# A graph layer on one core: block sums, magnitudes and z pairs of the first row group in another order and on other engines

**Profile.** How to read it: one execution, slowest core, us unless ns; L and a number is a source line. 1 busy time by engine, 2 the same in 40 slices (tenths; PEclk the granted TensorE clock), 3 DMA queues, 4 the chain that set the end, 5 groups by cost and what they waited for, 6 DMA issues and landing times.

```text
span 292.5 us, 3373 instructions
## 1 busy us (share of the span) xinstructions
PE 267.4 (91%) x1219; PEld 145.1 (50%) x1219; DVE 224.2 (77%) x492; ACT 171.6 (59%) x141; POOL 0.7 (0%) x6
## 2 busy tenths in 40 slices
PE   7798996799993999999999999999999989999950
PEld 4587883244441444555544454555444545544640
DVE  1369899999998497578987675779895479992694
ACT  0402895488887656667556966755678585516023
POOL 0000000000000000000000000000000000000000
PEclk9799999599998999999999999999999999999996
DMA  7999898088778968999876699998667997001102
GB/s 264 413 416 416 324 428 343 0 280 286 297 287 302 352 229 332 383 321 355 328 280 287 234 358 374 363 372 315 259 248 306 362 379 307 0 2 72 72 37 108
DMA packets 13696, 81.08 MB, mean 277 GB/s; under 512 B 1648, under 2 KB 2032, under 8 KB 5488
## 3 DMA queue, kind: packets, MB, share of 16 engines
q1 hardware_dynamic: 11952, 76.68, 69.1%
q10 hardware_dynamic: 1728, 4.20, 3.7%
HBM read 76.68 MB, written 4.19 MB: 276 GB/s over the span
## 4 chain that ended last, share of the span: by engine, by line
PE 53%; DVE 20%; ACT 14%; issue 6%; DMA 5%; ACTq 1%; DVEq 0%
PE q L651 38%; ACT ring L260 9%; PE aux L690 6%; DMA adj_sb<-adj_t 5%; PE q L644 3%; ACT z L279 3%; DVE rm L350 2%; DVE z L359 2%; PE q L690 2%; DVE st L385 2%; DVE ring L412 2%; DVE comb L369 2%; DVE comb L373 1%; DVE z L464 1%; PE aux L631 1%
## 5 line engine op out<-in xcount | busy, mean ns | idle before, releaser
L651 PE MATMUL q<-ring,st 128*128 128x512 fp8e3 x896 | 200.9, 384 | 9.0 <-DVE ring L417 5.0
L260 ACT ACTIVATE ring<-adj_sb,step_bias 128x2048 uint8<-128x2048 int32 x64 | 126.3, 1997 | 65.5 <-DMA adj_sb<-adj_t 46.5
L651 PEld LDWEIGHTS q<-ring,st 128*128 128x128 f16 x896 | 87.9, 99 | 116.3 <-DVE ring L417 5.8
L401 DVE TENSOR_TENSOR acc<-acc,ring 128x1024 uint16<-128x1024 uint16 x28 | 19.2, 687 | 26.4 <-ACT ring L260 26.4
L644 PE MATMUL q<-ws,scratch 128*128 128x256 f32 x128 | 30.4, 397 | 2.0 <-ACT ws L302 2.0
L412 DVE TENSOR_TENSOR ring<-ring 128x768 int32<-128x768 int32 x32 | 30.4, 950 | 0.1
L644 PEld LDWEIGHTS q<-ws,scratch 128*128 128x128 f32 x128 | 25.2, 199 | 6.3 <-ACT ws L302 2.4
L417 DVE TENSOR_TENSOR ring<-ring,neg 128x512 int32<-128x512 int32 x32 | 22.1, 692 | 3.4
L690 PE MATMUL aux<-wn,scratch 128*128 128x256 f32 x96 | 22.9, 381 | 1.1 <-DVE z L464 1.1
L690 PEld LDWEIGHTS aux<-wn,scratch 128*128 128x128 f32 x96 | 18.1, 190 | 5.4 <-DVE z L464 2.1
L410 DVE TENSOR_TENSOR acc<-acc,ring 128x1024 uint16<-128x1024 uint16 x28 | 19.1, 682 | 0.0
(11 more groups left out here) (77 smaller groups left out, 132.3 us busy)
## 6 DMA issues: line engine op xcount, KB each, us to landing
adj_sb<-adj_t SPq DMA_DIRECT2D x64, 1024.0 KB, 6.7
scratch<-x_t SPq DMA_DIRECT2D x8, 512.0 KB, 6.0
x_sb<-x_rows SPq DMA_DIRECT2D x8, 512.0 KB, 9.9
out<-z ACTq DMA_DIRECT2D x6, 512.0 KB, 2.6
out<-z ACTq DMA_DIRECT2D x3, 256.0 KB, 2.0
ring<-w_self SPq DMA_DIRECT2D x1, 512.0 KB, 3.8
ring<-w_nb SPq DMA_DIRECT2D x1, 512.0 KB, 7.2
bc<-b_comb ACTq DMA_DIRECT2D x1, 128.0 KB, 5.2
```

The costliest lines, as they stand in the source:

```text
L260: nc.scalar.activation(ring[:, v % SLOTS, k, 0:4, :], adj_sb[:, n % ADJ, :, :], ACT.Sigmoid, bias=step_bias[:], scale=STEP).then_inc(conv_ ...
L401: nc.vector.tensor_tensor(lanes, lanes, slot[:, :, 2:4, :].bitcast(U16), ALU.add).then_inc(summed, 1)
L651: last = nc.tensor.matmul(q[j][:], st[:, u, part, LEFT[j], k, :], ring[:, (U * g + u) % SLOTS, k, RIGHT[j], :].bitcast(F8), start=(u == 0 ...
```

**Starting point.**

- time, median of 3 runs: 295.18 us (295.09 to 295.31)
- the profiled execution's own time: 294.38 us
- its span: 292.5 us
- TensorE matmuls busy: 267.4 us (91%)
- VectorE busy: 224.2 us (77%)
- ScalarE busy: 171.6 us (59%)
- VectorE busy, 60 to 70 and 70 to 80 us: 9.69 and 9.69 us of 10
- TensorE busy, 50 to 60, 80 to 90 and 90 to 100 us: 7.40, 8.25 and 6.78 us of 10
- maxima of x on VectorE (L350): 8, mean 1212 ns
- drains of z on VectorE (L359): 16, mean 683 ns

**Computes.**

```python
def gnn(x, adj):                        # x 4096x256 f32, adj 4096x4096 int32 of 0 and 1
    mask = (adj > 0).astype(x.dtype)
    deg = sum(mask, axis=1, keepdims=True)
    agg = mask @ x / maximum(deg, 1.0)
    self_f = x @ W_self + b_self        # 256x256 weights
    nb_f = agg @ W_nb + b_nb
    out = concatenate([self_f, nb_f], -1) @ W_comb + b_comb
    return relu(out)
result = layernorm(x + gnn(x, adj))     # over the last axis, eps 1e-5
```

**Change tried.** The largest magnitude of each chunk of x is replaced by the sum of its absolute values, which ScalarE accumulates (`bound`) into a spare part of the adj buffer. The block sums of units 0 to 3 go to four places (`sums`): the old buffer, two ring slots that hold nothing yet, and a part of z; VectorE makes them between the first drains of z. The two high parts of the diagonal blocks are made by one instruction. Pairs 0 to 9 of z are drained as before; pairs 10 to 15 are copied by ScalarE, and the bias is added by VectorE in group 1. Pairs 13 to 15 are computed in `aux`, after units 3, 4 and 5. In group 0, unit 6 is no longer interleaved with unit 7. The order of the loads of x and of its transpose changes.

```diff
+AHEAD = 13
+ADDED = 10
...
+        def sums(u):
+            return (comb[:], early[0], early[1], late_z)[u] if u < 4 else comb[:]
...
         def z_bank(m):
-            return q[(m + 2) % 6]
+            return q[(m + 2) % 6] if m < AHEAD else aux
...
+            def bound(c):
+                act.wait_ge(x_landed[c], 16)
+                if c >= 2:
+                    act.wait_ge(bound_done, c - 1)
+                nc.scalar.activation(junk[:, c % 2, :].rearrange("p (t n) -> p t n", t=T),
+                                     x_sb[:, c % 2, T * (c // 2):T * (c // 2 + 1), :], ACT.Abs,
+                                     accum_out=rm8[:, c:c + 1]).then_inc(bound_done, 1)
+            def copy_z(m):
+                act.wait_ge(z_done, m + 1)
+                if m == AHEAD:
+                    act.wait_ge(hi_ready, 8)
+                    act.wait_ge(lo_ready, 12)
+                nc.scalar.activation(z[:, z_tile(m):z_tile(m) + 2, :], z_bank(m)[:].rearrange("p (a n) -> p a n", a=2),
+                                     ACT.Copy).then_inc(z_copied, 1)
...
-            convert(0)
-            split_hi(0)
+            bound(0)
+            bound(1)
             act.wait_ge(wn_product, 1)
             nc.scalar.activation(wn[:], q[Q6][:].rearrange("p (k n) -> p k n", k=KD), ACT.Copy).then_inc(wn_ready, 1)
-            convert(1)
+            for c in range(2, CHUNKS):
+                bound(c)
+            convert_half(0, 0)
+            split_hi(0)
+            convert_half(0, 1)
             split_hi(1)
-            convert(2)
-            split_hi(2)
-            split_hi(3)
-            convert(3)
-            for u in range(4, U):
+            copy_z(10)
+            convert_half(1, 0)
+            copy_z(11)
+            copy_z(12)
+            convert_half(1, 1)
+            for u in range(2, U):
                 split_hi(u)
                 convert(u)
+            copy_z(13)
+            convert(U)
+            copy_z(14)
+            convert(U + 1)
+            copy_z(15)
...
+            def add_bias(c):
+                dve.wait_ge(z_copied, 2 * c + 2 - ADDED)
+                at = z_tile(2 * c)
+                nc.vector.tensor_tensor(z[:, at:at + T, :], z[:, at:at + T, :],
+                                        bias[:].unsqueeze(1).to_broadcast([P, T, D]), ALU.add).then_inc(z_biased, 1)
...
-            absmax(0)
-            absmax(1)
...
-            for m in range(6):
-                drain_z(m)
-                absmax(m + 2)
-            dve.wait_ge(absmax_done, CHUNKS)
+            add_z(0)
+            combine(0)
+            add_z(1)
+            add_z(2)
+            combine(1)
+            add_z(3)
+            combine(2)
+            add_z(4)
+            combine(3)
+            add_z(5)
+            add_z(6)
+            dve.wait_ge(bound_done, CHUNKS)
             nc.vector.tensor_reduce(rm[:], rm8[:], AX.X, ALU.max).then_inc(rm_ready, 1)
-            drain_z(6)
-            combine(0)
...
-            drain_z(8)
+            add_z(8)
             dve.wait_ge(scale_ready, 1)
             split_lo(0)
-            drain_z(9)
-            combine(1)
-            drain_z(10)
+            add_z(9)
             operands(0)
-            drain_z(11)
             split_lo(1)
-            drain_z(12)
-            combine(2)
-            drain_z(13)
-            operands(1)
-            drain_z(14)
-            split_lo(2)
-            drain_z(15)
-            combine(3)
-            for u in range(2, U):
+            combine(4)
+            for u in range(1, U):
                 operands(u)
                 if u + 1 < U:
                     split_lo(u + 1)
-                if u + 2 < U:
+                if 4 <= u + 1 < U - 1:
                     combine(u + 2)
...
                         row_stats(g - 1, j)
+                        if g == 1:
+                            add_bias(5 + j)
...
-                if m >= 6:
+                if m >= AHEAD + 1:
+                    pe.wait_ge(z_copied, m - ADDED)
+                elif AHEAD > m >= 6:
                     pe.wait_ge(z_drained, m - 5)
...
-            for m in range(16):
+            for m in range(AHEAD):
                 z_pair(m)
...
             for g in range(G):
-                for u in range(U - 2 if g < G - 1 else U - 4):
+                for u in range((U - 1, U - 2, U - 2, U - 4)[g]):
                     unit(g, u)
+                    if g == 0 and 3 <= u <= 5:
+                        z_pair(AHEAD + u - 3)
...
                 for j in range(PRODUCTS):
-                    sixth = product(g, U - 2, j)
-                    if j == PRODUCTS - 1:
-                        sixth.then_inc(unit_done, 1)
+                    if g > 0:
+                        sixth = product(g, U - 2, j)
+                        if j == PRODUCTS - 1:
+                            sixth.then_inc(unit_done, 1)
                     product(g, U - 1, j).then_inc(q_done, 1)
```

More of the change, by code:

```diff
@@ L33 @@
 WARM = 7
+AHEAD = 13
+ADDED = 10
+DIAGONAL = N // H // P * D + P
 EPS = 1e-5
@@ L66, in sem @@
             return ctx.enter_context(nc.semaphore(name))
-        x_sb = sb("x_sb", [P, H, KP, D], F32)
+        x_flat = sb("x_flat", [P, H * DIAGONAL], F32)
         z = sb("z", [P, NT, D], F32)
@@ L117, in gnn_layer @@
         bb = comb[:].rearrange("p j k n -> p (j k) n")
+        x_sb = x_flat[:, 0:H * KP * D].rearrange("p (h k d) -> p h k d", h=H, k=KP)
+        x_diag = x_flat[:].rearrange("p (h a) -> p h a", h=H)
+        slot_bytes = UNIT * 7 * GROUP
+        early = [flat[:, k * slot_bytes:k * slot_bytes + 5 * UNIT * P * 4].bitcast(F32).rearrange(
+            "p (j k n) -> p j k n", j=5, k=UNIT) for k in (2, 3)]
+        late_z = z[:, 26:31, :].rearrange("p j (k n) -> p j k n", k=UNIT)
+        junk = adj_sb[:, 2].rearrange("p (c a) n -> p c (a n)", c=2).bitcast(F32)
         warm = acc[:].rearrange("p k n -> p (k n)").bitcast(BF16)
@@ L143, in gnn_layer @@
         z_drained = sem("z_drained")
-        absmax_done = sem("absmax_done")
+        bound_done = sem("bound_done")
+        table_set = sem("table_set")
+        z_copied = sem("z_copied")
+        z_biased = sem("z_biased")
         rm_ready = sem("rm_ready")
@@ L181, in gnn_layer, with z_tile, diagonal @@
         end_ready = sem("end_ready")
+        chunk = ((0, 0), (1, 0), (0, 1), (1, 1), (0, 2), (0, 3), (1, 2), (1, 3))
+        def z_tile(m):
+            return KP * chunk[m // 2][0] + T * chunk[m // 2][1] + 2 * (m % 2)
+        def diagonal(u):
+            at = UNIT * u * D
+            return x_diag[:, :, at:at + UNIT * D].rearrange("p h (k d) -> p h k d", k=UNIT)[:, :, :, 0:P]
+        def sums(u):
+            return (comb[:], early[0], early[1], late_z)[u] if u < 4 else comb[:]
         def tile0(g, j):
@@ L202, in load_xt @@
                     sp.wait_ge(z_done, 2 * (c - XT + 1))
-                sp.dma_start(xt[:, c % XT, :], x_t[c % 2, c // 2]).then_inc(xt_landed[c], 16)
+                sp.dma_start(xt[:, c % XT, :], x_t[chunk[c][0], chunk[c][1]]).then_inc(xt_landed[c], 16)
             def load_adj(n):
@@ L207, in load_adj @@
                     sp.wait_ge(conv_done, n - ADJ + 1)
+                elif n == 2:
+                    sp.wait_ge(bound_done, CHUNKS)
                 sp.dma_start(adj_sb[:, n % ADJ, :, :], adj_t[n // KP, n % KP]).then_inc(adj_landed[n % ADJ], 16)
@@ L211, in _ @@
             load_xt(0)
+            sp.dma_start(wn_in, w_nb).then_inc(wn_landed, 16)
             load_x(0)
             load_x(1)
-            sp.dma_start(wn_in, w_nb).then_inc(wn_landed, 16)
             load_xt(1)
@@ L217, in _ @@
             load_x(3)
+            load_xt(2)
             load_x(4)
-            load_xt(2)
             load_x(5)
+            load_xt(3)
             load_x(6)
             load_x(7)
-            load_xt(3)
             load_adj(0)
@@ L226, in _ @@
             load_adj(1)
+            load_xt(5)
             load_adj(2)
-            load_xt(5)
+            load_xt(6)
             load_adj(3)
-            load_xt(6)
             load_xt(7)
@@ L246, in _, with convert_half @@
         def _(act):
-            def convert(v):
[L249 to L261, removed]
+            def convert_half(v, k):
+                n = UNIT * v + k
+                act.wait_ge(adj_landed[n % ADJ], 16 * (n // ADJ + 1))
+                if k == 0 and v >= SLOTS:
+                    left = v - SLOTS
+                    if left % U == U - 1:
+                        act.wait_ge(q_done, PRODUCTS * (left // U + 1))
+                    else:
+                        act.wait_ge(unit_done, (U - 1) * (left // U) + left % U + 1)
+                if k == 0 and v in (2, 3):
+                    act.wait_ge(wn_product, 1)
+                    act.wait_ge(b_product, 1)
+                    act.wait_ge(hi_ready, 2 * v)
+                    act.wait_ge(lo_ready, 3 * v)
+                nc.scalar.activation(ring[:, v % SLOTS, k, 0:4, :], adj_sb[:, n % ADJ, :, :], ACT.Sigmoid,
```

(106 more changed lines are left out.)

**Estimate beforehand.** VectorE was taken to bound group 0 at first, then TensorE, waiting for `aux`; from 82.7 us, 84 matmuls (18.0 us), slow first pair and degrees end it near 106.1 us, 0.7 us earlier: 294.5 us, range 292.6 to 296.4 us.

**Effect.** New time over old: 0.9864, so faster.

The changed kernel takes 291.14 us (median of four runs, 290.88 to 292.3) beside 295.25 us for the kernel before in the same comparison; the ratio of the two is 0.9864, with a 95% interval from 0.9832 to 0.9896. That is about 4.0 us faster (0.0136 times 295.25), where 0.7 us had been forecast, and lies under the range. In a later comparison the same pair gave 0.9851 (0.9808 to 0.9894). The profiled execution took 290.88 us, with a span of 289.1 us.

The account below looks back on a forecast made before the run.

Parts of the forecast that it names:

- the mechanism in the second half of group 0: End of group 0: VectorE finishes earlier, but TensorE waits for `aux`, giving most back; end 106.1 us, 0.7 us earlier.
- stays near 32 us: Start of group 0: the scale, set by TensorE's z pairs, stays near 32 us although the maxima leave VectorE earlier.
- the sum: Group 0 after the scale: copy freeing `aux` near 82.6 us, then two z pairs and three units, end near 106.1 us.
- The new wait of TensorE behind unit 4: Group 0: TensorE stands still from near 73.5 us until ScalarE's copy, behind its conversion of unit 7, frees `aux` near 82.6 us.
- the added bias additions in group 1: Group 1, bound by TensorE: VectorE's added bias additions cost little; no size given.
- The forecast's chief danger: Group 0: ScalarE's chain slips 2 us more than summed; group ends near 108 us, kernel takes 296.4 us; slower by over 0.2%: 0.21.

**Why the forecast of a small gain was wrong in size.**

The forecast was faster by 0.7 us; measured were about 4.0 us (ratio 0.9864, interval 0.9832 to 0.9896). The direction and the mechanism in the second half of group 0 held. The step that failed is that the scale "stays near 32 us": in the profiles it was ready at 28.83 instead of 32.02 us, because a tiny activation at the start had moved a table load on ScalarE off the path to it. This 3.2 us is the larger part of the 4.3 us by which group 0 ended earlier in that pair of profiles. Over all runs it weighs less: taking that activation out again cost 2.5 us in one comparison and 1.1 us, not distinct from nothing, in another, and why the rest of the change gained more than the 0.7 us is in part open.

*What failed.* The forecast had the scale set by TensorE's z pairs and took their start as fixed. But the change has ScalarE run one tiny Sigmoid activation at the start, and with it the 1.28 us load of the function table runs at 1.73 us, while the weights are still arriving. Before, it ran at 8.02 us, between the fold of the self weights and the copy that all z pairs wait for. In the two traces the pairs start 1.37 us earlier (8.60 against 9.97 us), since TensorE idled 0.69 instead of 2.03 us, and the first sixteen matmuls take 3.72 instead of 5.41 us, at full clock instead of a granted 0.65 (10 to 12.5 us). That makes 3.05 us, and the scale follows with 3.2 us.

From the start of the pairs to the scale no other difference shows. With the sixteen matmuls at 5.41 us it took 22.05 us in the kernel before and 21.91 us in the changed kernel without that activation; with them at 3.72 us it took 20.23 us in both profiles of the changed kernel. So the forecast was right that taking the maxima off VectorE would not bring the scale forward, but its reason, the z pairs, was not the whole of it: in the trace of before the chain from 17.66 to 28.13 us runs through VectorE's own drains and maxima, back to back. In the changed kernel seven drains and four block sums fill as much time (16.34 to 26.69 us). That these are equally long was no part of the forecast, and is luck.

The Trainium skill, in "ScalarE: Activation LUTs", section "What ACT_TABLE_LOAD costs", gives 1283 ns for the load, and the trace agrees with 1.28 us; it counts a drain of about 1380 ns on top, which does not show here, as the copy starts 1.30 us behind the start of the load (8.02 and 9.32 us).

*What the runs say of its size.* With that activation alone taken out of the changed kernel, the ratio to the kernel before was 0.9948 on one chip and 0.9888 on another, against 0.9864 and 0.9851 with it: between 0.4 and 0.8% of the time, 1.1 to 2.5 us (0.0037 and 0.0084 times 295 us), of the 3.3 us by which the forecast fell short. Only the larger of these two differences is clear of the intervals, and there the two kernels were measured in different comparisons. The size varies at least because the lower clock is not certain: in that kernel, behind the same idle time of 2.03 us, the sixteen matmuls took 5.41 us in one profile and 3.72 us in another. The Trainium skill, in "TensorE: Matmul & The Clock Gate", Part 1, says that the number of slow matmuls of one kernel differs between runs; these two profiles, both of the changed kernel without the activation, agree. With eight idle matmuls put into that wait, and the table load left in it, they took 3.72 us, at a ratio of 0.9910; this interval overlaps the one without the idle matmuls, so what the clock alone is worth is not shown.

*Why it takes the rest of the change.* Put into the kernel before alone, the same activation brought the scale's row forward from 31.86 to 27.67 us and the time only to a ratio of 0.9981 (0.9950 to 1.0013). There ScalarE had to convert a tile of adj, which arrived at 29.05 us, ahead of the first split. The changed kernel splits first. The rest of the change, without the activation, is worth 1.5 to 3.3 us (0.0052 and 0.0112 times 295 us), where the forecast had 0.7 us for all of it. One reason may be that it lets an early scale count in those executions in which the clock stays up or the fold is short; that was read from the profiles and has no run of its own.

*What held.* From the scale on the sum was right: the copy that frees `aux` was forecast at 82.6 us, 50.6 us behind a scale at 32 us, and ended at 78.77 us, 49.9 us behind the scale at 28.83 us. ScalarE's conversion of unit 7 ended at 78.3 us (82.0 forecast) and VectorE's last combination at 73.1 us (76.7), each about 3.7 us early, like the group's end, 102.5 against 106.1 us. The new wait of TensorE behind unit 4, forecast as about 9 us, was 9.40 us, and the pair behind it took 3.73 us at half clock (3.5). It is real loss: with the copies of pairs 13 and 14 moved one conversion forward, and nothing else, the wait fell to 3.07 us and the ratio to 0.9643 (0.9569 to 0.9716), some 6.5 us below the changed kernel (0.0221 times 295 us). The forecast left the added bias additions in group 1 at little cost: group 0 ended 4.3 us earlier, and the spans differ by 3.4 us, so all the work behind group 0 lost 0.9 us at most in these two profiles.

That the sum fits this closely is partly the profile's luck. From the scale to the end of group 0 the forecast had 74.1 us and this profile 73.7 us; a second profile of the changed kernel has 75.1 us, with the scale ready at 27.53 us and the end at 102.7 us, so not every microsecond of an earlier scale is kept.

*The way to a slower time.* The forecast's chief danger was that ScalarE's chain slips by 2 us, with the group's end near 108 us. In the profiles of the changed kernel it did not slip. With the small activation taken out it did in one: ScalarE's conversions waited six times for loads of adj, 4.2 us in all, the way from the scale to the group's end took 76.6 us, and the group ended at 107.6 us, in an execution that took 297.14 us.

**What to carry to other kernels.**

Read a diff for instructions that produce nothing: here a dummy activation moved a table load that had stood between two engines, which cost its own time (1.37 us at the start of the z pairs) and, in two of the three profiles with that wait, a lower clock behind it (1.69 us). Before taking a point of the schedule as fixed, follow it back to the start of the trace and ask whether any line of the change touches that chain. When work is moved into a shared buffer, look at what stands ahead of the copy that frees it: here moving two copies one conversion forward on ScalarE cut a wait of TensorE from 9.40 to 3.07 us.

**What the runs showed of the hardware.**

Idle time of 2.03 us ahead of the z pairs was followed by a lower clock in two profiles (5.41 us for sixteen matmuls, in the kernel before and in the changed one without the activation) and by full clock in a third (3.72 us, again the changed one without the activation). The eight matmuls of the fold ahead of it took 3.40 us in one profile of the changed kernel and 2.02 us in the other. A trace of one execution thus shows one of several starts, and a point like the scale at 32 us can be the outcome of that and no property of the kernel.

A first activation that only copies had a table load ahead of it (7.19 us in the changed kernel without the small activation), and a second load came with the first Sigmoid (22.95 us). With Sigmoid first, one load at 1.73 us stands ahead of the copies, the absolute values and the Sigmoid, and the next comes at 248.80 us, ahead of the square root.
